# Eight cores, windowed attention: score products as three terms of 64 rows on alternating row halves, in place of two terms of 128 rows

## The chip, the cores and the metric

One Trainium2 chip, all 8 cores, one launch. Each core computes its own 512 of the 4096 tokens of the result, and for that the whole first attention layer over all tokens, each with its tokens turned round so that its own come first. The metric is device time in microseconds of the slowest core.

## The reference

Two transformer layers over 4096 tokens of 256 features, each an attention and a feed-forward part with a layer norm behind each. The change is in the first attention, whose scores are these (8 heads of 64, windows of 128 tokens, each query window looking at the key windows before, at and after it):

```python
bq = to_buckets(qk) * dh ** (-0.5)
bk = _look_around(to_buckets(qk), -1.0)
bv = _look_around(to_buckets(v), -1.0)
...
bq = bq * jnp.cos(qf) * qs + _rotate_half(bq) * jnp.sin(qf) * qs
inv_s = 1.0 / scale
bk = bk * jnp.cos(freqs) * inv_s + _rotate_half(bk) * jnp.sin(freqs) * inv_s
sim = jnp.einsum('bwie,bwje->bwij', bq, bk)
...
attn = jax.nn.softmax(sim, axis=-1)
out = jnp.einsum('bwij,bwje->bwie', attn, bv)
```

## The kernel before, in words

`windowed_attention` (L196 on) goes over a ring of 34 positions (32 windows and one more at each end). At position n it has the keys and values of block n, and scores them against the query windows n-1, n and n+1. The four engines run hand-written programs in the same steps, `for i in STEPS`, with i from -6 to 35: x is normalised and turned 5 positions ahead, projected to queries, keys and values 4 ahead, keys are turned 2 ahead, queries 2 ahead, scores made at i, probabilities applied to values at i-2 and projected out at i-3. All waits are semaphores with constants.

Products that need nearly full precision are made from values split in two parts: `high`, the value rounded to the fp32r type (by ScalarE, a cast), and `low`, the rest (by VectorE, value minus high). high x high + high x low + low x high is then the product; low x low is left out.

- Projection (`project`, L365): 12 matmuls of 128x512 in three terms. Weighing (`weigh`, L436): plain f32, 3 products of 128x65 for each head, each of which the trace shows as two matmuls. Output projection (`project_out`, L448): 12 of 128x256. Turning (`turn_rows` L370, `turn_out` L404, `turn_x` L352): transposes of 128x128.
- Scores (`score`, L421): one call per position and pair of heads. The heads of a pair lie in PSUM banks 0 and 1 of `p_scores`. For each head there are two matmuls over all 128 rows: the weights are `keys`, with the high part of the head's keys in its own 64 partitions and their low part in the other 64. The moving operand is first `queries_high`, which holds the high part of the head's queries in both halves (high x high and low x high in one), and then `queries_low`, which holds the low part in the head's own half and zeros in the other. Full positions have 384 moving columns (three windows); the first two and last two positions have 128 or 256.
- ScalarE (`keys_part` L492, `queries_part` L499 and L504) therefore casts each head's half apart and copies each half of the queries across; VectorE (L563, L573) subtracts each half apart; GpSimd zeroes `queries_low` once (L301).
- The order in a step on TensorE: score pair 0, turn out, weigh heads 0 to 3, score pair 1, project out, turn keys, score pair 2, weigh heads 4 and 5, turn x, score pair 3, turn queries, weigh heads 6 and 7, project. Each score call waits for the exponential of the pair before it (`exps`), since `p_scores` has one copy. ScalarE's order in a step: values, exponential 0, out part, exponential 1, keys part, exponentials 2 and 3, queries part, x part.

In the second layer's attention (`attention`, L2055 and L2071) the scores are bf16 matmuls of 112 rows, and the probabilities are applied with four matmuls at a time, each on its own strip of 32 array columns (`tile_position=(0, STRIP*s)`); L2079 transposes the result on the whole array.

Of the kernel before, what the change touches and what calls it, by code (L numbers as in the profile page):

```python
# [6 lines left out]
ALU = mybir.AluOpType  # L7
ACT = mybir.ActivationFunctionType
AX = mybir.AxisListType
F32 = mybir.dt.float32  # L10
F32R = mybir.dt.float32r
# [3 lines left out]
P = 128  # L15
# [9 lines left out]
PAIRS = L0_HEADS*L0_HD//P  # L25
# [166 lines left out]
def windowed_attention(nc, D, X, sums, moments, moments_after, inv_dev, totals, w_high, w_low, out_high, out_low):  # L192
# [4 lines left out]
    with ExitStack() as ctx:  # L197
        def sb(name, shape, dt=F32): return ctx.enter_context(nc.sbuf_tensor(name, shape, dt))
        def psum(name, shape, dt=F32): return ctx.enter_context(nc.psum_tensor(name, shape, dt))
        def sem(name): return ctx.enter_context(nc.semaphore(name))  # L200
# [14 lines left out]
        query_rows = sb("f_queries", [P, 2, INNER])  # L215


        keys = sb("f_key_parts", [P, 3, PAIRS, 2, P], F32R)
        queries_high = sb("queries_high", [P, PAIRS, 2, 3, P], F32R)
        queries_low = sb("queries_low", [P, PAIRS, 2, 3, P], F32R)  # L220
        own = lambda head: slice(64*head, 64*head+64)
        other = lambda head: own(1-head)
        probs = sb("f_probs", [P, 4, L0_HEADS, 3, P])
        values = sb("f_values", [P, VALUE_SLOTS, L0_HEADS, E])
        inv_total = sb("f_inv_total", [P, L0_HEADS])
# [6 lines left out]
        p_turn = psum("pf_turn", [P, PAIRS, P])  # L232
        p_scores = psum("pf_scores", [P, 2, 512])
# [6 lines left out]
        cleared = sem("l_cleared")  # L240
# [13 lines left out]
        keys_high_ready = sem("l_keys_high")  # L254
        keys_low_ready = sem("l_keys_low")
        queries_turned = sem("l_queries_turned")
        queries_high_ready = sem("l_queries_high")
        queries_low_ready = sem("l_queries_low")
        queries_repeated = sem("l_queries_repeated")
        scored = sem("l_scored")  # L260
        exps = sem("l_exps")
        masked = sem("l_masked")
# [35 lines left out]
        def _(pool):  # L298

            pool.memset(values[:, :, :, L0_HD:E], 1.0).then_inc(cleared, 1)  # L300
            pool.memset(queries_low[:, :, :, :, :].bitcast(F32), 0.0).then_inc(cleared, 1)  # L301
            def add_halves(rows, first):

                by_half = lambda a: a.rearrange("p (h s e) -> p h s e", s=2, e=L0_HD//2)
# [15 lines left out]
            for i in STEPS:  # L320
                if is_position(i-1): mask(i-1, 1)
                n = i+3
# [11 lines left out]
                n = i+5  # L334
# [9 lines left out]
        def _(pe):  # L344
# [61 lines left out]
            def score(n, pair):  # L406
                ws = windows_of(n)
                if pair == 0:

                    pe.wait_ge(keys_high_ready, n+1)  # L410
                    pe.wait_ge(keys_low_ready, n+1)
                    pe.wait_ge(queries_repeated, 2*ws[-1])
                    pe.wait_ge(queries_low_ready, ws[-1])

                if 4*n+pair: pe.wait_ge(exps, 4*n+pair)
                slots = sorted(w%3 for w in ws)
                q = slice(slots[0]*P, (slots[-1]+1)*P)

                for head in range(2):
                    for m, queries in enumerate((queries_high, queries_low)):  # L420
                        mm = pe.matmul(p_scores[:, head, q], keys[:, n%3, pair, head, :],  # L421
                                queries[:, pair, head].rearrange("p s q -> p (s q)")[:, q], start=m == 0, stop=m == 1)
                mm.then_inc(scored, 1)
            def weigh(w, heads):
                if heads[0] == 0:
# [41 lines left out]
        def _(act):  # L467
# [19 lines left out]
            def keys_part(n):  # L487
                act.wait_ge(keys_turned, n+1)

                if n >= 3: act.wait_ge(scored, 4*(n-2))  # L490
                for head in range(2):
                    ins = act.copy(keys[own(head), n%3, :, head, :], p_turn[own(head)])  # L492
                ins.then_inc(keys_high_ready, 1)
            def queries_part(w):
                act.wait_ge(queries_turned, w)

                if w >= 4: act.wait_ge(scored, 4*(w-1))
                for head in range(2):
                    ins = act.copy(queries_high[own(head), :, head, w%3, :], p_turn[own(head)])  # L499
                ins.then_inc(queries_high_ready, 1)  # L500

                act.wait_ge(queries_high_ready, w)
                for head in range(2):
                    act.copy(queries_high[other(head), :, head, w%3, :],  # L504
                            queries_high[own(head), :, head, w%3, :].bitcast(F32)).then_inc(queries_repeated, 1)
            def out_part(w):
                act.wait_ge(outs_turned, w)

# [14 lines left out]
        def _(dve):  # L523
# [34 lines left out]
            def keys_part(n):  # L558
                dve.wait_ge(keys_high_ready, n+1)

                if n >= 3: dve.wait_ge(scored, 4*(n-2))
                for head in range(2):
                    ins = dve.tensor_tensor(keys[other(head), n%3, :, head, :], p_turn[own(head)],  # L563
                            keys[own(head), n%3, :, head, :].bitcast(F32), ALU.subtract)
                ins.then_inc(keys_low_ready, 1)
            def queries_part(w):
                dve.wait_ge(queries_high_ready, w)

                if w == 1: dve.wait_ge(cleared, 2)

                if w >= 4: dve.wait_ge(scored, 4*(w-1))
                for head in range(2):
                    ins = dve.tensor_tensor(queries_low[own(head), :, head, w%3, :], p_turn[own(head)],  # L573
                            queries_high[own(head), :, head, w%3, :].bitcast(F32), ALU.subtract)
                ins.then_inc(queries_low_ready, 1)
            def out_part(w):
                dve.wait_ge(out_high_ready, w)

# [1751 lines left out]
```

## Time and profile before

| | us |
|---|---|
| median of 3 runs | 1178.68 |
| lowest and highest run | 1178.44, 1319.99 |
| span of the profiled execution, slowest core (2) | 1176.9 |
| spans of the eight cores | 1167.9 to 1176.9 |
| TensorE busy in the span | 1040.9 (88%) |
| VectorE, ScalarE, GpSimd busy | 575.1, 667.1, 343.1 |

The profile is of one execution; its span runs from the first to the last instruction of a core. PE is TensorE, PEld its weight loads, DVE VectorE, ACT ScalarE, POOL GpSimd. The first attention layer takes from about 26 us to about 520 us of the span. A matmul's duration in the trace reaches from its start through the pipeline to its end, so consecutive ones overlap, and the distance between starts is the rate. Weight loads stand as rows of their own.

### The profile page before, as it was taken

What the parts mean: (1) busy time and instruction counts of PE and PEld (TensorE: products, weight loads), DVE (VectorE), ACT (ScalarE), POOL (GpSimd) and SP (SyncE); (2) the same over time, 40 slices, a digit from 0 to 9 for tenths busy, and PEclk for the clock granted to TensorE, in tenths of its full rate; (3) what the DMA queues carried; (4) which work ended last, traced back from release to release, by engine and by line L of the source; (5) the groups of instructions that cost most, each with busy time, mean ns of one, the idle gap of its engine ahead of it and who ended that gap; (6) DMA issues with size and microseconds to landing.
All of it is one profiled execution on the core that took longest, in us unless ns stands there. A gap on an engine that the chain in (4) does not pass through costs nothing. (4 is left out here: it accounts for less than half of the span.)

```text
span 1176.9 us, 17965 instructions; the slowest of 8 cores (1167.9 to 1176.9 us)
## 1 busy us (share of the span) xinstructions
PE 1040.9 (88%) x6848; PEld 780.5 (66%) x6848; DVE 575.1 (49%) x1187; ACT 667.1 (57%) x851; POOL 343.1 (29%) x353
## 2 busy tenths in 40 slices
PE   0689999999999999971999999797999999999485
PEld 0569999999999999870799899696323232322354
DVE  5665666666666665333565554498003113040286
ACT  1365565655555555312743553154898989898231
POOL 3456555555555555212210010033000000000031
PEclk9999999999999999885899999899999999999788
DMA  7100000000000000004000000048557364430000
GB/s 211 52 11 14 10 10 10 10 11 10 10 10 11 11 5 1 1 3 110 1 1 1 1 1 1 1 139 204 121 99 98 55 95 64 63 56 8 18 1 18
DMA packets 38822, 45.82 MB, mean 39 GB/s; under 512 B 4800, under 2 KB 30400, under 8 KB 38720
## 3 DMA queue, kind: packets, MB, share of 16 engines
q1 hardware_dynamic: 38720, 44.49, 18.3%
q8 instruction: 60, 0.98, 0.4%
q14 instruction: 42, 0.34, 0.1%
HBM read 36.87 MB, written 7.60 MB: 38 GB/s over the span
## 5 line engine op out<-in xcount | busy, mean ns | idle before, releaser
L2104 ACT ACTIVATE probs<-scores 128x1536 f32<-128x1536 f32 x171 | 239.2, 1448 | 21.7 <-PE scores L2055 13.8
L436 PE MATMUL pf_out<-f_values,f_probs 128*128 128x65 f32 x1536 | 184.5, 274 | 0.0
L436 PEld LDWEIGHTS pf_out<-f_values,f_probs 128*128 128x128 f32 x1536 | 183.3, 194 | 0.0
L480 ACT ACTIVATE f_probs<-pf_scores 128x768 f32<-128x768 f32 (+2 forms) x136 | 105.3, 774 | 132.4 <-PE pf_scores L421 128.6
L317 POOL TENSOR_TENSOR f_probs<-f_probs,seen 128x512 f32<-128x512 f32 x128 | 146.3, 1163 | 36.8 <-ACT f_probs L480 36.6
L2071 PE MATMUL out_strips<-probs,V_all 128*32 128x512 f32 x1024 | 136.4, 605 | 0.0
L2055 PE MATMUL scores<-query_rows,key_rows 112*128 112x512 bf16 x448 | 116.6, 382 | 0.0
L2055 PEld LDWEIGHTS scores<-query_rows,key_rows 112*128 112x128 bf16 x448 | 33.2, 97 | 119.0 <-ACT probs L2104 97.2
L421 PE MATMUL pf_scores<-queries_high,f_key_parts 128*128 128x384 f32 (+2 forms) x272 | 99.5, 368 | 9.3 <-ACT f_probs L480 6.7
L2115 DVE COPY strips<-out_strips 128x512 f32<-128x512 f32 x4 | 2.8, 691 | 197.6 <-PE out_strips L2071 197.6
L421 PE MATMUL pf_scores<-queries_low,f_key_parts 128*128 128x384 f32 (+2 forms) x272 | 90.3, 334 | 0.0
L1116 ACT ACTIVATE hidden<-p_h,b 128x512 f32<-128x512 f32 x64 | 44.2, 690 | 77.2 <-PE p_h L1069 76.4
L544 DVE TENSOR_TENSOR f_products<-pf_qk,f_turns 128x512 f32<-128x512 f32 x132 | 84.0, 682 | 2.2 <-PE pf_qk L365 2.0
L1459 POOL TENSOR_TENSOR X<-X 128x1024 f32<-128x1024 f32 x1 | 2.3, 2349 | 281.4 <-SPq L1440 281.4
L1145 DVE TENSOR_TENSOR h_low<-hidden,h_high 128x512 fp32r<-128x512 f32 x64 | 56.1, 877 | 48.2 <-ACT h_high L1119 47.4
L340 POOL TENSOR_TENSOR x_low<-x_whole,x_high 128x256 fp32r<-128x256 f32 x34 | 25.2, 742 | 165.6 <-issue 158.1
L1082 PE MATMUL p_y<-w_high,h_high 128*128 128x256 f32 x256 | 72.9, 285 | 0.0
L1082 PE MATMUL p_y<-w_low,h_high 128*128 128x256 f32 x256 | 72.4, 283 | 0.0
L1082 PE MATMUL p_y<-w_high,h_low 128*128 128x256 f32 x256 | 72.4, 283 | 0.0
L573 DVE TENSOR_TENSOR queries_low<-pf_turn,queries_high 64x512 fp32r<-64x512 f32 x64 | 44.1, 689 | 43.9 <-ACT queries_high L499 43.4
L421 PEld LDWEIGHTS pf_scores<-queries_high,f_key_parts 128*128 128x128 f32 x272 | 52.3, 192 | 17.4 <-ACT f_probs L480 9.7
L563 DVE TENSOR_TENSOR f_key_parts<-pf_turn,f_key_parts 64x512 fp32r<-64x512 f32 x68 | 46.9, 689 | 33.7 <-ACT f_key_parts L492 33.1
(221 smaller groups left out, 2201.4 us busy)
## 6 DMA issues: line engine op xcount, KB each, us to landing
key_rows<-k_parts SPq DMA_DIRECT2D x96, 128.0 KB, 5.2
k_parts<-parts SPq DMA_DIRECT2D x16, 384.0 KB, 5.2
f_turns<-in_turned SPq DMA_DIRECT2D x34, 128.0 KB, 2.1
X<-in_x SPq DMA_DIRECT2D x8, 512.0 KB, 11.1
query_rows<-q_parts SPq DMA_DIRECT2D x48, 64.0 KB
ffn_weights<-in_w SPq DMA_DIRECT2D x2, 1024.0 KB, 10.6
key_rows<-in_kpos SPq DMA_DIRECT2D x16, 128.0 KB, 3.2
slope_diag<-in_sdiag SPq DMA_DIRECT2D x4, 384.0 KB
```

What stands on the lines that cost most here:

```text
L317: pool.tensor_tensor(met, met, seen[:, side, table:table+1, :].to_broadcast([P, 4, P]), ALU.mult).then_inc(masked, 1)
L421: mm = pe.matmul(p_scores[:, head, q], keys[:, n%3, pair, head, :], queries[:, pair, head].rearrange("p s q -> p (s q)")[:, q], start=m == ...
L436: mm = pe.matmul(outs[:, h//4, h%4, :], probs[:, n%4, h, w%3, :], values[:, n%VALUE_SLOTS, h, :], start=b == 0, stop=b == 2, skip_group_ch ...
L480: act.activation(probs[:, n%4, 2*pair:2*pair+2, slots[0]:slots[-1]+1, :].rearrange("p h s q -> p h (s q)"), p_scores[:, :, slots[0]*P:(slo ...
L544: ins = dve.tensor_tensor(products[:, f, :].rearrange("p (h e) -> p h e", e=L0_HD), p_qk[:, :].rearrange("p (h e) -> p h e", e=L0_HD), tur ...
L563: ins = dve.tensor_tensor(keys[other(head), n%3, :, head, :], p_turn[own(head)], keys[own(head), n%3, :, head, :].bitcast(F32), ALU.subtract)
L1082: mm = pe.matmul(p_y[:, n%2, 0:DIM], a[:, c%2, m, t*P:t*P+P], b[:, m, :], start=i == 0, stop=i == len(terms)-1)
L1116: act.activation(hidden[:, n%2, :], p_h[:, n%3, :], ACT.Gelu, bias=b1[:, m:m+1]).then_inc(activated, 1)
L1145: dve.tensor_tensor(h_low[:, c%2, m, :], hidden[:, n%2, :], h_high[:, c%2, m, :].bitcast(F32), ALU.subtract).then_inc(h_low_ready, 1)
L2055: mm = pe.matmul(out, keys, before, start=True, stop=True)
L2071: mm = pe.matmul(out_strips[STRIP*s:STRIP*s+STRIP, quad%2, :], head_strip(V_all, t, STRIPS*quad+s), probs[:, unit//3%4, unit%3*BANK:(unit% ...
L2104: act.activation(probs[:, n%4, 0:(end-first)*BANK], scores[:, n%2, 0:end-first, :].rearrange("p a b -> p (a b)"), ACT.Exp).then_inc(exps_d ...
```

## The change

Keys and queries are stored as whole high and low arrays of 128 partitions, head 0 of a pair in partitions 0 to 63 and head 1 in 64 to 127. The score product becomes three terms (high x high, high x low, low x high), each over the 64 rows of a head, issued for the two heads in turn, with `tile_position=(64*head, 0)`. The repeated half of `queries_high`, the zeroed half of `queries_low` and the `queries_repeated` semaphore go; casts and subtractions cover 128 partitions at once.

```diff
-        keys = sb("f_key_parts", [P, 3, PAIRS, 2, P], F32R)
-        queries_high = sb("queries_high", [P, PAIRS, 2, 3, P], F32R)
-        queries_low = sb("queries_low", [P, PAIRS, 2, 3, P], F32R)
-        own = lambda head: slice(64*head, 64*head+64)
-        other = lambda head: own(1-head)
+        keys_high = sb("keys_high", [P, 3, PAIRS, P], F32R)
+        keys_low = sb("keys_low", [P, 3, PAIRS, P], F32R)
+        queries_high = sb("queries_high", [P, PAIRS, 3, P], F32R)
+        queries_low = sb("queries_low", [P, PAIRS, 3, P], F32R)
+        rows_of = lambda head: slice(64*head, 64*head+64)
...
-            pool.memset(queries_low[:, :, :, :, :].bitcast(F32), 0.0).then_inc(cleared, 1)
...
-                    pe.wait_ge(queries_repeated, 2*ws[-1])
+                    pe.wait_ge(queries_high_ready, ws[-1])
...
-                for head in range(2):
-                    for m, queries in enumerate((queries_high, queries_low)):
-                        mm = pe.matmul(p_scores[:, head, q], keys[:, n%3, pair, head, :],
-                                queries[:, pair, head].rearrange("p s q -> p (s q)")[:, q], start=m == 0, stop=m == 1)
+                terms = ((keys_high, queries_high), (keys_high, queries_low), (keys_low, queries_high))
+                for m, (keys, queries) in enumerate(terms):
+                    for head in range(2):
+                        mm = pe.matmul(p_scores[:, head, q], keys[rows_of(head), n%3, pair, :],
+                                queries[rows_of(head), pair].rearrange("p s q -> p (s q)")[:, q], start=m == 0,
+                                stop=m == len(terms)-1, tile_position=(64*head, 0))
...
-                for head in range(2):
-                    ins = act.copy(keys[own(head), n%3, :, head, :], p_turn[own(head)])
-                ins.then_inc(keys_high_ready, 1)
+                act.copy(keys_high[:, n%3], p_turn[:, :, :]).then_inc(keys_high_ready, 1)
...
-                for head in range(2):
-                    ins = act.copy(queries_high[own(head), :, head, w%3, :], p_turn[own(head)])
-                ins.then_inc(queries_high_ready, 1)
-
-                act.wait_ge(queries_high_ready, w)
-                for head in range(2):
-                    act.copy(queries_high[other(head), :, head, w%3, :],
-                            queries_high[own(head), :, head, w%3, :].bitcast(F32)).then_inc(queries_repeated, 1)
+                act.copy(queries_high[:, :, w%3, :], p_turn[:, :, :]).then_inc(queries_high_ready, 1)
...
-                for head in range(2):
-                    ins = dve.tensor_tensor(keys[other(head), n%3, :, head, :], p_turn[own(head)],
-                            keys[own(head), n%3, :, head, :].bitcast(F32), ALU.subtract)
-                ins.then_inc(keys_low_ready, 1)
+                dve.tensor_tensor(keys_low[:, n%3], p_turn[:, :, :], keys_high[:, n%3].bitcast(F32),
+                        ALU.subtract).then_inc(keys_low_ready, 1)
...
-                for head in range(2):
-                    ins = dve.tensor_tensor(queries_low[own(head), :, head, w%3, :], p_turn[own(head)],
-                            queries_high[own(head), :, head, w%3, :].bitcast(F32), ALU.subtract)
-                ins.then_inc(queries_low_ready, 1)
+                dve.tensor_tensor(queries_low[:, :, w%3, :], p_turn[:, :, :], queries_high[:, :, w%3, :].bitcast(F32),
+                        ALU.subtract).then_inc(queries_low_ready, 1)
```

Line numbers of the changed kernel are a few lower than before: `score`'s matmul is L420, the casts L491 and L496, the subtractions L553 and L559.

TensorE before, a full step, from the end of the projection through score pair 0 to the turning of the heads' output (`heads_out`). `pf_scores` is `p_scores`, `f_key_parts` is `keys`:

```order
L365 MATMUL pf_v<-w_qkv_high,x_low 128x512
L421 MATMUL pf_scores<-queries_high,f_key_parts 128x384 [waits l_queries_low,l_queries_repeated,l_exps,l_keys_low,l_keys_high]
L421 MATMUL pf_scores<-queries_low,f_key_parts 128x384
L421 MATMUL pf_scores<-queries_high,f_key_parts 128x384
L421 MATMUL pf_scores<-queries_low,f_key_parts 128x384
L404 MATMUL pf_turn<-f_ident,f_heads_out 128x128 [waits l_queries_low,l_queries_high,l_divided]
```

The same place in the changed kernel:

```order
L363 MATMUL pf_v<-w_qkv_high,x_low 128x512
L420 MATMUL pf_scores<-queries_high,keys_high 128x384 [waits l_queries_low,l_queries_high,l_exps,l_keys_low,l_keys_high]
L420 MATMUL pf_scores<-queries_high,keys_high 128x384
L420 MATMUL pf_scores<-queries_low,keys_high 128x384 x2
L420 MATMUL pf_scores<-queries_high,keys_low 128x384 x2
L402 MATMUL pf_turn<-f_ident,f_heads_out 128x128 [waits l_queries_low,l_queries_high,l_divided]
```

Nothing around the group has moved; the group has six matmuls for four, the heads in turn. (128x384 is the size of the output; the rows that are summed over are not in it.)

ScalarE before, from the values of one step to the first of the repeats:

```order
L473 COPY f_values<-pf_v 128x8x64 [waits l_weighed,l_v_ready]
L480 ACTIVATE f_probs<-pf_scores 128x768 [waits l_weighed,l_scored]
L510 CAST out_turned_high<-pf_turn 128x512 [waits l_projected,l_outs_turned]
L480 ACTIVATE f_probs<-pf_scores 128x768 [waits l_weighed,l_scored]
L492 CAST f_key_parts<-pf_turn 64x4x128 [waits l_scored,l_keys_turned]
L492 CAST f_key_parts<-pf_turn 64x4x128
L480 ACTIVATE f_probs<-pf_scores 128x768 [waits l_weighed,l_scored] x2
L499 CAST queries_high<-pf_turn 64x4x128 [waits l_scored,l_queries_turned]
L499 CAST queries_high<-pf_turn 64x4x128
L504 CAST queries_high<-queries_high 64x4x128 [waits l_queries_high]
```

The same step in the changed kernel:

```order
L473 COPY f_values<-pf_v 128x8x64 [waits l_weighed,l_v_ready]
L480 ACTIVATE f_probs<-pf_scores 128x768 [waits l_weighed,l_scored]
L501 CAST out_turned_high<-pf_turn 128x512 [waits l_projected,l_outs_turned]
L480 ACTIVATE f_probs<-pf_scores 128x768 [waits l_weighed,l_scored]
L491 CAST keys_high<-pf_turn 128x512 [waits l_scored,l_keys_turned]
L480 ACTIVATE f_probs<-pf_scores 128x768 [waits l_weighed,l_scored] x2
L496 CAST queries_high<-pf_turn 128x4x128 [waits l_scored,l_queries_turned]
L486 CAST x_high<-x_whole 128x256 [waits l_v_ready,l_whole_ready]
```

One cast stands where two stood, ahead of exponential 2 and behind exponential 3, and the two repeats are gone.

## Rows read from the trace of the kernel before

**Rows 1.** The page's header: the span of the slowest core.

```profile
span 1176.9 us, 17965 instructions; the slowest of 8 cores (1167.9 to 1176.9 us)
```

**Rows 2.** Windows: length, busy PE, PEld, DVE, ACT, POOL (instructions), granted clock, DMA share, GB/s.

```profile
100.00:400.00 300.00, 300.00 (x2186) 284.52 (x2185) 186.50 (x383) 173.19 (x277) 174.04 (x196) 1.00 0.04 11
```

**Rows 3.** Waits of TensorE, 100 to 520 us: total, times, longest.

```profile
PE pf_turn L404 <- DVE f_heads_out L589: 2.1, 3, 1.0
PE pf_scores L421 <- DVE queries_low L573: 1.9, 1, 1.9
```

**Rows 4.** Waits of TensorE, 20 to 100 us.

```profile
PE pf_scores L421 <- ACT f_probs L480: 6.7, 9, 2.0
PE pf_turn L370 <- DVE f_key_parts L563: 3.4, 2, 3.2
```

**Rows 5.** Timeline of TensorE, score pair 1: start, duration, engine, line, operation, tiles.

```profile
269.73 0.50 PE L436 MATMUL pf_out<-f_values,f_probs 128*128 128x65 f32 x3
...
270.29 0.34 PE L421 MATMUL pf_scores<-queries_low,f_key_parts 128*128 128x384 f32 x1
...
270.83 0.28 PE L448 MATMUL pf_x<-w_out_high,out_turned_high 128*128 128x256 f32 x1
...
284.32 0.34 PE L421 MATMUL pf_scores<-queries_low,f_key_parts 128*128 128x384 f32 x1
```

**Rows 6.** Timeline of TensorE, start of score pairs 2 and 0.

```profile
272.25 0.60 PE L370 MATMUL pf_turn<-f_ident,f_keys 128*128 128x128 f32 x4
...
272.87 0.34 PE L421 MATMUL pf_scores<-queries_low,f_key_parts 128*128 128x384 f32 x1
...
280.10 0.39 PE L365 MATMUL pf_v<-w_qkv_high,x_low 128*128 128x512 f32 x1
...
280.50 0.34 PE L421 MATMUL pf_scores<-queries_low,f_key_parts 128*128 128x384 f32 x1
```

**Rows 7.** Timeline of TensorE, start of score pair 3.

```profile
274.67 0.39 PE L352 MATMUL pf_x<-f_ident,f_xn 128*128 128x128 f32 x2
274.95 0.44 PE L421 MATMUL pf_scores<-queries_high,f_key_parts 128*128 128x384 f32 x1
275.23 0.34 PE L421 MATMUL pf_scores<-queries_low,f_key_parts 128*128 128x384 f32 x1
```

**Rows 8.** Timeline of ScalarE, 272.3 to 275.9 us.

```profile
272.89 1.18 ACT L492 CAST f_key_parts<-pf_turn 64x512 fp32r<-64x512 f32 x2 [1.05 <-PE pf_turn L370]
274.09 0.81 ACT L480 ACTIVATE f_probs<-pf_scores 128x768 f32<-128x768 f32 x1
```

**Rows 9.** Timeline of TensorE, a score group with 128 moving columns.

```profile
501.69 0.28 PE L421 MATMUL pf_scores<-queries_low,f_key_parts 128*128 128x128 f32 x1
...
501.91 0.27 PE L421 MATMUL pf_scores<-queries_low,f_key_parts 128*128 128x128 f32 x1
```

**Rows 10.** Timeline of TensorE, second layer; 128*32 is a matmul on one column strip.

```profile
901.06 0.61 PE L2071 MATMUL out_strips<-probs,V_all 128*32 128x512 f32 x4
901.61 0.66 PE L2079 MATMUL out_strips<-ident_all,strips 128*128 128x128 f32 x4
902.10 1.46 PE L2055 MATMUL scores<-query_rows,key_rows 112*128 112x512 bf16 x6
...
902.75 0.81 PE L2055 MATMUL scores<-query_rows,key_rows 112*128 112x512 bf16 x3
903.49 1.06 PE L2071 MATMUL out_strips<-probs,V_all 128*32 128x512 f32 x8
904.49 0.82 PE L2055 MATMUL scores<-query_rows,key_rows 112*128 112x512 bf16 x3
```

**Rows 11.** Groups by line: count, busy us, mean ns, idle before and its releaser.

```profile
L492 ACT CAST f_key_parts<-pf_turn 64x512 fp32r<-64x512 f32 x68 | 39.5, 581 | 31.7 <-PE pf_turn L370 31.3
L510 ACT CAST out_turned_high<-pf_turn 128x512 fp32r<-128x512 f32 x32 | 18.6, 580 | 11.9 <-PE pf_turn L404 11.9
L563 DVE TENSOR_TENSOR f_key_parts<-pf_turn,f_key_parts 64x512 fp32r<-64x512 f32 x68 | 46.9, 689 | 33.7 <-ACT f_key_parts L492 33.1
```

More of the change, by code:

```diff
@@ L258, in windowed_attention @@
         queries_low_ready = sem("l_queries_low")
-        queries_repeated = sem("l_queries_repeated")
         scored = sem("l_scored")
@@ L561, in keys_part @@
                 if n >= 3: dve.wait_ge(scored, 4*(n-2))
-                for head in range(2):
-                    ins = dve.tensor_tensor(keys[other(head), n%3, :, head, :], p_turn[own(head)],
-                            keys[own(head), n%3, :, head, :].bitcast(F32), ALU.subtract)
-                ins.then_inc(keys_low_ready, 1)
+                dve.tensor_tensor(keys_low[:, n%3], p_turn[:, :, :], keys_high[:, n%3].bitcast(F32),
+                        ALU.subtract).then_inc(keys_low_ready, 1)
             def queries_part(w):
                 dve.wait_ge(queries_high_ready, w)
-                if w == 1: dve.wait_ge(cleared, 2)
                 if w >= 4: dve.wait_ge(scored, 4*(w-1))
-                for head in range(2):
-                    ins = dve.tensor_tensor(queries_low[own(head), :, head, w%3, :], p_turn[own(head)],
-                            queries_high[own(head), :, head, w%3, :].bitcast(F32), ALU.subtract)
-                ins.then_inc(queries_low_ready, 1)
+                dve.tensor_tensor(queries_low[:, :, w%3, :], p_turn[:, :, :], queries_high[:, :, w%3, :].bitcast(F32),
+                        ALU.subtract).then_inc(queries_low_ready, 1)
             def out_part(w):
```

## The prediction

> **What bounds the kernel now.** I read first the header of the page and the windows over the first layer. The span of the profiled execution is 1176.9 us on its slowest core [rows 1]; the median of the runs is 1178.68, so about 1.8 us lie around the span, and I add them at the end. Between 100 and 400 us TensorE is busy for all of 300 us at a granted clock of 1.00, which is the 2.4 GHz level, and VectorE, ScalarE and GpSimd for 58 to 62% of it [rows 2]. The reader should see that this stage is TensorE's alone: the list of what TensorE waited for between 100 and 520 us has 4.0 us in it [rows 3]. The ramp, before 100 us, holds other waits: 6.7 us for exponentials, 3.4 us for the low parts of keys from VectorE [rows 4].
>
> So the change is priced on TensorE, by the distance between starts. (A matmul row's own duration covers its way through the pipeline; distances between starts are what adds up.) One step of the 34 is about 14.0 us long: the second matmul of the same group starts at 270.29 and again at 284.32 [rows 5]. It holds four score groups of 4 matmuls. Within a group the starts lie about 0.175 us apart (270.29 to 270.83 is three of them and 0.54), so four take 0.70 us. The first of a group differs by what stands ahead of it:
> - after a weighing (L436), third start 269.73 + 2x0.11 = 269.95, to the second score matmul at 270.29 is 0.34 where 0.11 + 0.175 = 0.285 would do [rows 5]: 0.055 more.
> - after the transposes of x, 274.67 + 0.11 = 274.78 to 275.23 is 0.45 against 0.285: 0.16 more [rows 7]. Here TensorE waits. ScalarE casts the keys from 272.89 to 274.07 in two halves, and only then runs the exponential of pair 2, 274.09 to 274.90 [rows 8]; the score group of pair 3 waits for that.
> - after the transposes of keys: four from 272.25, second score matmul at 272.87; less 0.175 that is 0.445 for four transposes and nothing more. After the projection: 280.10 + 0.23 + 0.175 = 280.505, and the row has 280.50 [rows 6].
>
> Two more prices of a weight load. With 128 columns moving, score matmuls should come every 0.06 us (a third of 0.175), but start 0.11 apart, 501.69, then two later 501.91 [rows 9]: they are bound by the load of their weights, which is 0.11 us for this type. A load that nothing hides costs about that too: at 274.95 the first of a group starts, its second 0.28 later, 0.105 + 0.175 [rows 7].
>
> **What TensorE does after.** Each group of 4 matmuls over 128 rows becomes 6 over 64 rows, two heads in turn: 3 rounds of two. Three costs decide.
>
> (1) The rounds. No row of before has two row halves at work. The nearest is the second layer, where four matmuls on four column strips go in rounds: a burst of two rounds takes 903.49 to 904.49, and from the second round's start at 901.06 to the next line's at 901.61 it is 0.55, which leaves 0.45 for the first round of four [rows 10]. Four starts share one round: the row at 901.06 has all four in 0.61 us of busy time, one after the other they would need four rounds. Ends: both heads at once, 3 x 0.175 = 0.525 us, or one after the other, 6 x 0.175 = 1.05 us. I take 0.525, the nearest row. Against 0.70 it saves 0.175.
>
> (2) The change of array shape, twice a group. The same rows price it. Three score matmuls of 512 columns take 0.65 (902.10 to 902.75), but 902.75 to the first strip matmul at 903.49 is 0.74: 0.09 more. Back: the second round's 0.55 is 0.10 more than the first's 0.45 [rows 10]. I take 0.095 for each, 0.19 a group. Ends: nothing, if halves of rows need no emptying of the array, and 0.15, a change with its bare f32 load, 0.10 + 0.05 at 901.61 [rows 10].
>
> (3) The load behind it. After strips, four transposes take 901.61 to 902.10 = 0.49 [rows 10], where four in the first layer take 0.44 [rows 6]: 0.05 more, so the load isn't hidden across the change. Plain f32 weights show 0.055 in [rows 5] too, and I take that; for the scores' weights it is 0.105. Ends: nothing and the load of both halves, 0.21.
>
> By the Trainium skill (TensorEngine Tiling (Array Packing), Key Properties), changing the tiling mode, not just the tile, drains TensorE; [rows 10] agree with their 0.09 and 0.10 us. This rule speaks against the change, and by it the sum is the one below; without it the first rival holds.
>
> The four groups of a step, after minus before:
> - weighing to output projection: in 0.095 + 0.055, rounds 0.525, out 0.095 + 0.105, together 0.875, against 0.055 + 0.71 = 0.765: +0.11
> - turning keys to weighing: in 0.095 + 0.105, rounds 0.525, out 0.095 + 0.055, together 0.875, against 0.70: +0.175
> - turning x to turning queries: 0.875, against 0.70 + 0.16 of waiting for ScalarE: +0.015. The wait goes, since the keys' cast is one of 0.58 us in place of two, and the load it left bare is counted.
> - projection to turning heads: 0.875 against 0.71: +0.165
>
> Together +0.465 us a step, 34 steps: +15.8 us. The 16 groups of 128 or 256 columns at the two ends (4 positions x 4 pairs) have starts 0.117 apart instead, so they save 0.12 where the others save 0.175: +0.9 us, left out.
>
> **The other engines.** ScalarE: a cast of half the partitions costs 581 ns, one of all 128 costs 580 (L510), so keys and queries each save one a step, 1.16 us, and the two repeats (L504) go as well. VectorE: two subtractions of 689 each become one, whose price I take as the same, since on ScalarE half the partitions cost as much as all: twice a step, 1.4 us less [rows 11]. Both are hidden: TensorE leaves no room in 100 to 400 us [rows 2]. The clearing of queries_low on GpSimd goes; it comes ahead of the stage's first tile, and the waits of the ramp that matter name ScalarE and VectorE [rows 4]: nothing. No DMA is moved. In the ramp, the chain transposes, cast, subtraction, next transposes gets 0.58 + 0.69 = 1.27 us shorter wherever TensorE waits for a low part. It does so twice in the ramp, 3.2 us and 0.2, and once for 1.9 after 100 us [rows 3, 4]; at most 1.27 + 0.2 + 1.27 = 2.7 us can go there. Some of the ramp's 6.7 us for exponentials, queued behind the same casts, may go too. Bounds 0 and 6; I take 3 us.
>
> Sum: 1176.9 + 15.8 - 3 = 1189.7 span, + 1.8 = 1191.5, say 1192 us.
>
> **Rivals.**
> 1. *No emptying between row shapes* (faster). Then both drains and the bare loads go, each group is 0.525: -0.185, -0.175, -0.335 (with the wait) and -0.185 = -0.88 a step, x 34 = -29.9, less 3: 1178.7 - 32.9 = 1146 us. For it: within the first layer, changes among matmuls of 65, 128, 384 and 512 columns cost nothing beyond a load [rows 5 to 7]. Against: the only rows with another array shape do pay, both ways [rows 10]. It decides from a shape change under about 0.05 us.
> 2. *The two halves' weight loads go one after the other.* Six loads at 0.11 and the last stream of 0.175 are 0.835, where I counted 0.105 + 0.525 = 0.63: +0.205 x 136 groups = +28 us, 1220 us. For it: a round of 0.175 is shorter than two loads of 0.11 [rows 9]. Against: the four loads of a strip round, though of 32 columns each, add nothing that shows between its two rounds [rows 10].
> 3. *The heads take turns: no overlap of halves* (slower; the change then doesn't do what it says). Rounds of 0.35: 120 full groups x 0.525 + 16 short ones x 0.35 = +68.6, 1261 us. For it: no row shows two row halves at work, and here both write all 128 output partitions, where strips write 32 each. Against: the order alternates halves and banks, and strips overlap fully. It decides as soon as a round costs over 0.25.
>
> The Trainium skill (TensorE: Matmul & The Clock Gate, Measured speedup vs the span model) reports four row tiles of 32 rows at 3.07 times one; no run here shows it yet. An estimate from that page for two halves would be near the 0.175 a round that I took.
>
> **How the numbers follow.** Forecast (both at once, shape changes paid) 0.42; rival 1 0.18; rival 2 0.15; rival 3 0.25. The bounds of (2) and (3), one at a time, put the forecast between 1172 (no bare loads: -0.16 in three groups and -0.105 in the fourth, x 34 = -20) and 1207 (0.15 a change: 8 x 0.055 x 34 = +15). The range takes in rival 1 at 1146 and reaches to 1263, just past rival 3's centre: about half of each lies outside, 0.2 together. A measurement of this kernel tells about 2%, 23.6 us, so under 1155.1 is faster and over 1202.3 slower. Faster: most of rival 1, 0.16. Same: most of the forecast, and a partial rival 1, 0.42. Slower: rivals 2 and 3 and a tail of the forecast, 0.42.
>
> **What would show it.** In the profile after: a step of about 14.5 us; within a group six starts in three close pairs (a few ns) 0.175 apart; from the last pair to the next line 0.27 or more; from the line before, 0.1 to 0.2 more than now; no wait of pair 3 for ScalarE. Six starts evenly 0.175 apart mean rival 3, pairs 0.22 or more apart rival 2, and a group of 0.53 in all rival 1. I'd be wrong altogether if VectorE or ScalarE became the bound, which no row suggests, or if TensorE's granted clock left 1.00 in 100 to 400 us.

## The result and the profile after

Before: 1178.68 us. After: 1186.08 us (median of 5 runs, 1185.09 to 1286.4). The ratio is 1.0059, with a 95% interval of 1.0043 to 1.0075: 0.6% slower, which is inside the 2% that I called no change. In the run of 1286.4 us the cores of one die showed a lower granted clock than the others; such slow runs are left out of every ratio here. The page's header:

```profile
span 1184.1 us, 18311 instructions; the slowest of 8 cores (1175.2 to 1184.1 us)
```

The span grew by 7.2 us [rows 1]. The windows, 100 to 400 us of the slowest core, with the columns of [rows 2]:

```profile
100.00:400.00 300.00, 300.00 (x2260) 254.54 (x2260) 151.96 (x331) 116.92 (x186) 166.36 (x185) 1.00 0.03 10
```

TensorE is still busy for all of it at a granted clock of 1.00; ScalarE has fallen from 173 to 117 us and VectorE from 187 to 152, and nothing came of that in this stretch. What TensorE waited for, 20 to 100 us and then 100 to 530 us (total, times, longest):

```profile
PE pf_scores L420 <- ACT f_probs L480: 5.0, 7, 1.9
PE pf_turn L368 <- DVE keys_low L553: 1.3, 1, 1.3
```

```profile
PE pf_turn L402 <- DVE f_heads_out L574: 3.1, 4, 1.0
PE pf_x L448 <- ACT out_turned_high L501: 1.4, 1, 1.4
PE pf_scores L420 <- DVE queries_low L559: 0.4, 1, 0.4
```

Against [rows 3, 4], the waits for the low part of the keys went from 3.4 to 1.3 us and the single one for the low part of the queries from 1.9 to 0.4.

TensorE's timeline, score pair 1 and the same place a step later ("x2" is the two heads of a round, whose starts are 1 to 4 ns apart):

```profile
269.00 0.83 PE L436 MATMUL pf_out<-f_values,f_probs 128*128 128x65 f32 x6
269.76 0.44 PE L420 MATMUL pf_scores<-queries_high,keys_high 64*128 64x384 f32 x2
270.04 0.34 PE L420 MATMUL pf_scores<-queries_low,keys_high 64*128 64x384 f32 x2
270.22 0.33 PE L420 MATMUL pf_scores<-queries_high,keys_low 64*128 64x384 f32 x2
270.48 0.39 PE L448 MATMUL pf_x<-w_out_high,out_turned_high 128*128 128x256 f32 x1
270.71 0.28 PE L448 MATMUL pf_x<-w_out_low,out_turned_high 128*128 128x256 f32 x1
270.83 0.28 PE L448 MATMUL pf_x<-w_out_high,out_turned_low 128*128 128x256 f32 x1
...
284.63 0.34 PE L420 MATMUL pf_scores<-queries_low,keys_high 64*128 64x384 f32 x2
```

Three rounds of two take the place of four matmuls. The step is 284.63 - 270.04 = 14.59 us, where it was 14.03 [rows 5]. The rounds lie 0.18 apart, as the four did. The cost stands at the edges of the group:
- In: the last of the six weighings starts at 269.00 + 5 x 0.11 = 269.55, the first round 0.21 later, 0.10 more than the rate.
- The first round lasts 0.28 (269.76 to 270.04), 0.105 more than the others: a bare load of weights.
- Out: 270.22 to 270.48 is 0.26, 0.09 more than a round.
- The next line's first matmul lasts 0.23 (270.48 to 270.71) where its others take 0.12: the second bare load, 0.11.

Pairs 2 and 3:

```profile
272.55 0.44 PE L420 MATMUL pf_scores<-queries_high,keys_high 64*128 64x384 f32 x2
272.83 0.33 PE L420 MATMUL pf_scores<-queries_low,keys_high 64*128 64x384 f32 x2
273.00 0.34 PE L420 MATMUL pf_scores<-queries_high,keys_low 64*128 64x384 f32 x2
273.27 0.77 PE L436 MATMUL pf_out<-f_values,f_probs 128*128 128x65 f32 x5
...
274.66 0.39 PE L350 MATMUL pf_x<-f_ident,f_xn 128*128 128x128 f32 x2
274.98 0.44 PE L420 MATMUL pf_scores<-queries_high,keys_high 64*128 64x384 f32 x2
...
275.43 0.34 PE L420 MATMUL pf_scores<-queries_high,keys_low 64*128 64x384 f32 x2
275.70 0.66 PE L368 MATMUL pf_turn<-f_ident,f_queries 128*128 128x128 f32 x4
276.19 0.67 PE L436 MATMUL pf_out<-f_values,f_probs 128*128 128x65 f32 x5
```

Each group has the same two edges. Four transposes behind a group take 0.49 (275.70 to 276.19) against 0.44 [rows 6]: 0.05 for a bare load of plain f32.

**The account.** I took the starts of the exponentials from the traces of all 8 cores and averaged them over the cores, after minus before. The first exponential comes 3.1 us earlier. The next three steps give 2.7, the fourth costs 0.4, the 26 full steps cost 14.1 (26 x 0.544), the last three steps give 3.4, and the tail up to the last output projection costs 1.4: the stage ends 6.7 us later (-3.1 - 2.7 + 0.4 + 14.1 - 3.4 + 1.4). The other stages add 1.1. The sum is +7.9 in the cores' mean span; the slowest core has +7.2. What adds the other stages' 1.1 is open.

The end's 3.4 us have a place of their own. In the cores' mean the step with TensorE's wait for the queries' low part is 1.3 us shorter, the step behind it 2.8 us (13.8 to 11.0), and the last one 0.7 us longer. Timeline of TensorE **before**, with the wait in brackets:

```profile
476.08 0.41 PE L421 MATMUL pf_scores<-queries_high,f_key_parts 128*128 128x384 f32 x1 [1.86 <-DVE queries_low L573]
...
477.52 5.22 PE L436 MATMUL pf_out<-f_values,f_probs 128*128 128x65 f32 x24
```

The windows of that core have TensorE at half its granted clock behind that wait, the 1.2 GHz level (last column but two):

```profile
477.00:483.00 6.00, 6.00 (x31) 6.00 (x30) 0.69 (x1) 1.30 (x2) 0.00 (x0) 0.51 0.01 3
483.00:487.00 4.00, 4.00 (x19) 4.00 (x18) 0.27 (x1) 0.81 (x1) 1.94 (x2) 0.50 0.00 0
```

The same place **after**:

```profile
481.88 0.44 PE L420 MATMUL pf_scores<-queries_high,keys_high 64*128 64x384 f32 x2 [0.43 <-DVE queries_low L559]
...
483.10 2.79 PE L436 MATMUL pf_out<-f_values,f_probs 128*128 128x65 f32 x24
```

The 24 weighings take 2.79 us in place of 5.22. Six of the 8 cores had such a drop before at 475 to 478 us; cores 4 and 7 had the same wait of 1.86 us and no drop, and their step is 10.6 us long there where it is 13.8 to 15.4 on the six. After, no core has it. Two, 5 and 7, have a drop at 516 to 518 us instead, behind a wait of 1.03 us; their tail is 26.8 and 26.9 us long where it is 23.6 to 24.3 on the other six, and core 7 is the slowest.

### The profile page after: what moved, and what is told of

Read it like the earlier page. It is cut to its first block and busy times, and to the rows that moved or that the text cites. A ratio compares the mean times of both kernels' runs of the same rounds, so it can differ in the third digit from the quotient of the medians.

```text
span 1184.1 us, 18311 instructions; the slowest of 8 cores (1175.2 to 1184.1 us)
## 1 busy us (share of the span) xinstructions
PE 1052.3 (89%) x7120; PEld 748.8 (63%) x7120; DVE 526.4 (44%) x1121; ACT 586.7 (50%) x721; POOL 340.9 (29%) x352
## 5 line engine op out<-in xcount | busy, mean ns | idle before, releaser
L2089 ACT ACTIVATE probs<-scores 128x1536 f32<-128x1536 f32 x171 | 239.1, 1448 | 21.5 <-PE scores L2040 13.8
L436 PE MATMUL pf_out<-f_values,f_probs 128*128 128x65 f32 x1536 | 187.7, 276 | 0.0
L436 PEld LDWEIGHTS pf_out<-f_values,f_probs 128*128 128x128 f32 x1536 | 180.9, 194 | 8.0 <-issue 7.6
L473 ACT COPY f_values<-pf_v 128x512 f32<-128x512 f32 x34 | 20.0, 587 | 100.1 <-PE pf_v L363 100.1
L304 POOL TENSOR_TENSOR f_queries<-f_products 128x256 f32<-128x256 f32 x64 | 45.8, 736 | 67.9 <-DVE f_products L535 67.9
L420 PE MATMUL pf_scores<-queries_high,keys_high 64*128 64x384 f32 (+2 forms) x272 | 58.8, 429 | 5.6 <-ACT f_probs L480 5.0
L1054 PE MATMUL p_h<-n_x_high,w_high 128*128 128x512 f32 x128 | 51.5, 402 | 5.5 <-issue 2.9
L1024 POOL TENSOR_TENSOR normed<-normed,b 128x1024 f32<-128x1024 f32 x8 | 19.7, 2458 | 115.3 <-PE p_turn L1042 115.3
```

The lines of the kernel that those rows point to most:

```text
L304: yield pool.tensor_tensor(by_half(rows)[:, :, s], by_half(products[:, first, :])[:, :, s], by_half(products[:, first+1, :])[:, :, 1-s], A ...
L420: mm = pe.matmul(p_scores[:, head, q], keys[rows_of(head), n%3, pair, :], queries[rows_of(head), pair].rearrange("p s q -> p (s q)")[:, q] ...
L436: mm = pe.matmul(outs[:, h//4, h%4, :], probs[:, n%4, h, w%3, :], values[:, n%VALUE_SLOTS, h, :], start=b == 0, stop=b == 2, skip_group_ch ...
L1054: mm = pe.matmul(p_h[:, n%3, :], a[:, k, m*P:m*P+P], b[:, k, :], start=i == 0, stop=i == len(terms)-1)
L2089: act.activation(probs[:, n%4, 0:(end-first)*BANK], scores[:, n%2, 0:end-first, :].rearrange("p a b -> p (a b)"), ACT.Exp).then_inc(exps_d ...
```

## The experiments

Each ratio is against runs of the kernel before on the same chip (medians there 1180.02, 1181.92 and 1179.88 us in the three sets). "After" and "before" say which kernel an edit starts from.

### Do the two halves run together, and what does a round cost?

**heads_in_order** (after): the three matmuls of head 0, then the three of head 1.

```diff
-                for m, (keys, queries) in enumerate(terms):
-                    for head in range(2):
+                for head in range(2):
+                    for m, (keys, queries) in enumerate(terms):
```

> The changed kernel with the six matmuls of a group issued head by head (three terms of head 0, then three of head 1) in place of in turn; same work. Theory: two row halves overlap only when neighbours in issue order lie on different halves, so only the last term of head 0 and the first of head 1 share a round: 5 rounds in place of 3, +0.35 us in 120 full groups and +0.23 in 16 short ones, +46 us: about 1232 us, step 14.6 + 1.4 = 16.0 us. Rival: the halves don't depend on the order, 1186 us. Second rival: no sharing at the seam either, 6 rounds, 1254 us.

Measured: 1190.2 us, ratio 1.0081 (1.005 to 1.0112). The theory expected the overlap to be lost, and it fell. Timeline of TensorE:

```profile
281.45 0.45 PE L420 MATMUL pf_scores<-queries_high,keys_high 64*128 64x384 f32 x2
281.73 0.35 PE L420 MATMUL pf_scores<-queries_low,keys_high 64*128 64x384 f32 x2
281.91 0.34 PE L420 MATMUL pf_scores<-queries_high,keys_low 64*128 64x384 f32 x2
```

Head 1's first matmul starts 10 ns after head 0's first, ahead of the two matmuls of head 0 that stand between them in the program. By the Trainium skill (TensorE: Matmul & The Clock Gate, The mechanism) matmuls start and end strictly in the program's order; these rows differ, and the measurement decides.

**two_rounds** (after): the third term, low keys by high queries, is left out.

```diff
-                terms = ((keys_high, queries_high), (keys_high, queries_low), (keys_low, queries_high))
+                terms = ((keys_high, queries_high), (keys_high, queries_low))
```

> The changed kernel without its third term (low part of keys times high part of queries is left out): two rounds a group. Theory: a round costs its stream, 0.17 us with 384 columns and 0.115 with fewer: -0.17 x 120 - 0.115 x 16 = -22 us, about 1164 us, and the entry and exit of the group keep their 0.2 and 0.26 us. Rival: a good part of the 0.17 is the weight load, which the bare loads around the group would then also show, and less than 16 us go (over 1170 us).

Measured: 1172.7 us, ratio 0.9933 (0.9905 to 0.9961). In the profiled run the 26 full steps fell by 18.4 us, 0.707 a step or 0.177 a round, and the cores' mean span by 21. So a round of both heads costs what one matmul over 128 rows cost. The median alone, over 1170, would have spoken for the rival; it gives only 15 us back: in 6 of the 8 runs one or two cores ran some 10 us longer than the rest, at a mean granted clock of 0.945 to 0.948 against 0.955.

**far_in_turn** and **far_in_order** (after): each score matmul cut into three of 128 columns, 18 a group, once with the heads in turn (the lines below) and once nine of head 0, then nine of head 1.

```diff
+                    for c in range(slots[0], slots[-1]+1):
+                        for head in range(2):
+                            mm = pe.matmul(p_scores[:, head, c*P:c*P+P], keys[rows_of(head), n%3, pair, :],
+                                    queries[rows_of(head), pair, c], start=m == 0,
...
```

> The changed kernel with each matmul of 384 columns cut in three of 128 (18 in a group, the two heads in turn). Same sums. Theory: bound by the load of the weights, 0.11 us a round, 9 rounds: 1.03 us where 0.52 were, +0.5 us in 120 groups, +60 us, about 1247 us. Rival: the two halves' loads queue up where streams are short, 0.2 us a round, +150 us.

> The same 18 matmuls, but nine of head 0 and then nine of head 1, so that partners for a round lie nine apart in place of three. Theory (after heads_in_order: TensorE lets a half run ahead of instructions of the other, over a distance that nine matmuls and their loads don't exceed): within 10 us of the run in turn. Rival (the distance is short, a few instructions): of nine rounds of head 0 most run alone, up to +0.9 us a group more, +110 us over the run in turn.

Measured: 1244.34 us in turn (one run), 1377.2 us in order. The rival was right about the order. Timeline of TensorE in far_in_order, one group:

```profile
300.38 0.55 PE L421 MATMUL pf_scores<-queries_high,keys_high 64*128 64x128 f32 x3
300.77 0.49 PE L421 MATMUL pf_scores<-queries_low,keys_high 64*128 64x128 f32 x3
301.00 0.32 PE L421 MATMUL pf_scores<-queries_high,keys_high 64*128 64x128 f32 x1
301.10 0.27 PE L421 MATMUL pf_scores<-queries_high,keys_low 64*128 64x128 f32 x1
...
301.38 0.49 PE L421 MATMUL pf_scores<-queries_low,keys_high 64*128 64x128 f32 x3
301.72 0.49 PE L421 MATMUL pf_scores<-queries_high,keys_low 64*128 64x128 f32 x3
```

Six of head 0 run alone, head 1's first comes in at 301.00 when head 0 has three left, and then six of head 1 run alone. So a half started past three waiting matmuls of the other and, here, not past more. In heads_in_order a head had only three, which is why I take its order to have cost so little. In turn, nine rounds lie 0.11 apart, the load of one set of weights [rows 9], and a group takes 1.35 us against 0.92. Two halves' loads one after the other would have made that 0.22 a round. Hence loads of the two halves do go together. By the Trainium skill (TensorEngine Tiling (Array Packing), Key Properties) different tiles can execute loads and matmuls in parallel; the 0.11 agrees.

### What does a visit to the other array shape cost?

**visit_halves** and **visit_whole** (before): ahead of each group two extra matmuls of 16 columns, over the 64 rows of each head or over all 128. Their output is overwritten.

```diff
+                    pe.matmul(p_scores[:, head, q.start:q.start+16], keys[rows, n%3, pair, head, :],
+                            queries_high[rows, pair, head, slots[0], 0:16], start=True, stop=True,
+                            tile_position=(64*head, 0))
```

> The kernel before, with one round of two matmuls of 64 rows and 16 columns (one on each row half) ahead of each score group; their output is overwritten, so nothing of the result changes. It adds to each of 136 groups the way into row halves and back. Theory (shape changes and bare loads cost): 0.095 + 0.105 + 0.01 in, 0.095 + 0.105 back, 0.41 us a group, +56 us: about 1234 us. Rival (shape changes are free, only the added loads cost): one round at 0.11, +15 us, 1194 us.

> Control of the run with visits of 64 rows: the same two extra matmuls of 16 columns ahead of each group, but over all 128 rows, so without a change of shape; their output is overwritten. Theory: two loads of 0.11 us, 0.22 us a group, +30 us: about 1209 us, with no jump at the group's edges. Rival (an extra matmul ahead of a group costs as much whatever its shape): the same as the run with 64 rows, within 5 us.

Measured: 1233.15 us, ratio 1.0458 (1.0421 to 1.0495), for the halves; 1209.52 us, 1.0253 (1.0215 to 1.0291), for the whole. Timeline of TensorE behind the projection, visit_halves and then visit_whole:

```profile
272.82 0.40 PE L365 MATMUL pf_v<-w_qkv_high,x_low 128*128 128x512 f32 x1
273.14 0.28 PE L421 MATMUL pf_scores<-queries_high,f_key_parts 64*128 64x16 f32 x2
273.35 0.44 PE L426 MATMUL pf_scores<-queries_high,f_key_parts 128*128 128x384 f32 x1
273.63 0.34 PE L426 MATMUL pf_scores<-queries_low,f_key_parts 128*128 128x384 f32 x1
```

```profile
278.81 0.40 PE L365 MATMUL pf_v<-w_qkv_high,x_low 128*128 128x512 f32 x1
279.05 0.28 PE L420 MATMUL pf_scores<-queries_high,f_key_parts 128*128 128x16 f32 x2
279.19 0.42 PE L424 MATMUL pf_scores<-queries_high,f_key_parts 128*128 128x384 f32 x1
279.44 0.34 PE L424 MATMUL pf_scores<-queries_low,f_key_parts 128*128 128x384 f32 x1
```

From the last projection to the second score matmul it is 0.40 without extras [rows 6], 0.63 with whole ones and 0.81 with halves. So a visit costs 0.41 and two extra whole matmuls 0.23. Over the kernel the two differ by (1233.15 - 1209.52)/136 = 0.174 us a group, two changes of shape at about 0.09. Rival 1, no emptying, was wrong.

### Which part gave back the rest?

**split_halves** (after): the casts and subtractions one head at a time again; no repeats, no clearing. The cast of the keys, as one of the four:

```diff
-                act.copy(keys_high[:, n%3], p_turn[:, :, :]).then_inc(keys_high_ready, 1)
+                for head in range(2):
+                    ins = act.copy(keys_high[rows_of(head), n%3], p_turn[rows_of(head), :, :])
+                ins.then_inc(keys_high_ready, 1)
```

> The changed kernel with only its casts and subtractions undone: keys and queries are cast on ScalarE and subtracted on VectorE one head's 64 partitions after the other, as before (still without the repeats). Theory: what the ramp and the end gave back (first exponential 3.4 us earlier, first three steps 2.3 us shorter, the wait of 1.9 us at 476 us gone) comes from this shorter chain, so most of it is lost again: +4 to +9 us, about 1192 us, steady step unchanged at 14.6 us. Rival: the ramp gained from the repeats and the clearing that were dropped, and this run stays at 1186 us.

Measured: 1202.1 us, ratio 1.0181 (1.0165 to 1.0198), against 1.0059: the merged casts are worth 1.2%, some 14 us, more than either theory had. Full steps stay at 14.6. In the cores' mean the first exponential comes 3.4 us later than in the kernel after, the next three steps cost 2.5 more, the last three 4.8 and the tail 1.8. The timeline and windows of the end:

```profile
492.14 0.45 PE L420 MATMUL pf_scores<-queries_high,keys_high 64*128 64x384 f32 x2 [1.71 <-DVE queries_low L566]
...
493.40 5.18 PE L436 MATMUL pf_out<-f_values,f_probs 128*128 128x65 f32 x24
```

```profile
495.00:500.00 5.00, 5.00 (x24) 4.44 (x24) 0.00 (x0) 0.12 (x1) 0.00 (x0) 0.50 0.00 0
```

The wait for the queries' low part is back, and on six of the 8 cores the half clock behind it. The change is therefore two: the form of the score product, +1.8%, and the merged casts, -1.2%. That the repeats or the clearing alone had given the time back is refuted, since they stay out here. That the merged casts would give it with the repeats still in place is not shown, and the next run speaks against it.

**signal_each_half** (before): can the gain at the ends be had without the row halves? Each half's cast gets a signal of its own, so VectorE subtracts head 0's part while ScalarE casts head 1's.

```diff
-                    ins = act.copy(keys[own(head), n%3, :, head, :], p_turn[own(head)])
-                ins.then_inc(keys_high_ready, 1)
+                    act.copy(keys[own(head), n%3, :, head, :], p_turn[own(head)]).then_inc(keys_high_ready, 1)
...
-                dve.wait_ge(keys_high_ready, n+1)
...
+                    dve.wait_ge(keys_high_ready, 2*n+head+1)
```

> The kernel before, with its two casts of keys and of queries each signalled on its own, so that VectorE subtracts head 0 while ScalarE still casts head 1. Same work on every engine. Theory: the chain from transposes to low parts is 0.58 us shorter, which ends waits in the ramp (3.2 us at 49.7) and shortens the 1.9 us at 476: -1 to -3 us, and another -4 if the clock then stays at its upper level there: 1172 to 1177.5 us. Rival: those waits are limited by something else, 1178.7 us.

Measured: 1178.27 us, ratio 0.9967 (0.9955 to 0.9979): faster than both kernels, by little. Windows of its slowest core in the stretch where the kernel before has 0.51:

```profile
477.00:483.00 6.00, 6.00 (x38) 5.90 (x38) 0.77 (x2) 1.40 (x2) 0.00 (x0) 0.75 0.01 3
```

Its wait there is still 1.69 us, and the clock still falls, on all eight cores: for 3.4 us on five, 6.8 on one, 10.2 on two. What the wait ends with has changed, as the timeline shows:

```profile
475.24 1.26 ACT L502 CAST queries_high<-queries_high 64x512 fp32r<-64x512 f32 x2
476.71 0.66 PE L421 MATMUL pf_scores<-queries_high,f_key_parts 128*128 128x384 f32 x1 [1.69 <-ACT queries_high L502]
```

L502 is the pair of repeats, which end at 476.50. VectorE's low part is ready before them, so the shorter way to it gained 0.17 us and not 0.58. The repeats are a second chain of nearly the same length: in the kernel after they are gone and both merges count, 0.58 + 0.69 = 1.27 us, and the wait fell from 1.71 (split_halves) to 0.43.

**vector_casts_head1** (signal_each_half, with VectorE casting head 1's keys), to take the 0.16 us out of the step that pair 3 waits for ScalarE [rows 7, 8]:

```diff
+                dve.tensor_copy(keys[own(1), n%3, :, 1, :], p_turn[own(1)]).then_inc(keys_high_dve, 1)
```

> The kernel of the run signal_each_half, and VectorE casts head 1's half of the keys itself (one more operation of 0.69 us a step on VectorE, one less of 0.58 on ScalarE). Theory: the 0.16 us that TensorE waits in each full step for exponential 2, queued behind the keys' second cast, goes: 29 x 0.16 = -4.6 us on top of the run before it, so 1168 to 1173 us, step 13.9 us. Rival: VectorE's extra operation delays the low parts of the keys, the turning of the queries waits for them, and the step stays at 14.0 us or grows.

Measured: 1179.06 us, ratio 0.9986 (0.9976 to 0.9996). The 26 full steps fell by 1.4 us against signal_each_half, 0.05 a step and not 0.16. Its timeline (lines are one higher than before) shows why:

```profile
274.30 1.39 DVE L564 TENSOR_TENSOR f_key_parts<-pf_turn,f_key_parts 64x512 fp32r<-64x512 f32 x2
274.82 0.39 PE L353 MATMUL pf_x<-f_ident,f_xn 128*128 128x128 f32 x2
274.96 0.42 PE L422 MATMUL pf_scores<-queries_high,f_key_parts 128*128 128x384 f32 x1
...
275.57 0.33 PE L422 MATMUL pf_scores<-queries_low,f_key_parts 128*128 128x384 f32 x1
275.84 0.63 PE L371 MATMUL pf_turn<-f_ident,f_queries 128*128 128x128 f32 x4
```

Pair 3 no longer waits: it starts 0.14 behind the first transpose of x, where it was 0.28 [rows 7]. But the queries are turned 0.27 behind the group's last matmul, 0.10 more than the rate, because VectorE ends the keys' low part only at 275.69. The rival held in the main: VectorE's extra operation took back most of what ScalarE gave.

**weigh_first** (before) and **weigh_first_each_half** (signal_each_half): at the last position but two, weighings go ahead of the group that waits 1.86 us, and VectorE divides earlier.

```diff
+                if i == RING-3: weigh(i-2, range(0, 4))
                 if is_position(i): score(i, 0)
```

> The kernel before, with one move at the end of the stage: in the first step without a projection ahead of it (position 31) TensorE weighs heads 0 to 3 before score pair 0, and VectorE divides window 28 before it makes the low part of the last queries. Same work. Theory: the 1.9 us wait for that low part at 476 us is what lets the clock fall to its lower level for 10 us on six of eight cores (the step is 15.4 us there, 10.6 on the two cores whose clock stayed up). The wait becomes about 1.1 us for the division, the clock stays up more often: -1 us for sure, -5 us where the drop goes, 1173 to 1177 us. Rival: the drop comes anyway, as the 1.1 us or the next waits are enough, and 1177.5 to 1179 us are measured.

> Both edits that kept the order of the score products and shortened waits: the kernel of signal_each_half with the move of weigh_first. Theory: the two add up, -4 us (measured for the first) and -1 to -5: 1170 to 1174 us, and faster than both kernels of the study. Rival: the first already took what the second can give, as both act on the same wait at 476 us: 1175 us or more.

Measured: 1179.14 us, ratio 0.9996 (0.9984 to 1.0008), and 1177.72 us, 0.998 (0.9968 to 0.9992). In both the rival held: no gain beyond what the signals give. In weigh_first the wait of 1.86 us became one of 1.1 ahead of the weighings; the clock was still at the half level for 3 to 7 us on six cores, and on two it did not fall there. The last three steps are 1.8 us shorter in the cores' mean, and the mean span only 0.2. So moving this one wait brings little, and whether one without any wait there would keep the level was not tried.

## Why the prediction was right, step by step, and where it was off

I forecast 1192 us and no change; it was 1186.08. The mechanism was right in the group, and off at the two ends of the stage. In the cores' mean span the forecast of 15.8 - 3 = +12.8 us became +7.9: 3.7 less because only 26 steps are full, 2.0 more because a full step costs more, 4.4 less at the two ends, 1.1 more in the other stages. That the dearer step made up for part of the rest is luck.

- **Rounds at 0.175, both heads at once**: right. 0.174 in the group, 0.177 by two_rounds. Rival 3 was excluded by the first row of after. Its counter-argument, that the order alternates the heads, wasn't needed: heads_in_order pairs them too.
- **Shape change 0.095 each way**: right. 0.10 in, 0.09 out; visit_halves and visit_whole give 0.174 for both. The row of another layer with another tile shape [rows 10] carried over, and that is what decided against rival 1.
- **Bare loads**: off beside the weighing, on both sides. For the scores' weights 0.105 was right, but I counted only the 0.055 of [rows 5] behind a weighing, where it is 0.105 like everywhere else. I also read that 0.055 as a price of plain f32 weights, and it stands ahead of the scores' weights. For the weighing's own weights I took it too, near the 0.05 of the transposes, and it is 0.10: twelve weighings behind a group take 1.55 us, behind transposes 1.45, as these rows of after show.

```profile
477.29 1.55 PE L436 MATMUL pf_out<-f_values,f_probs 128*128 128x65 f32 x12
...
480.00 1.45 PE L436 MATMUL pf_out<-f_values,f_probs 128*128 128x65 f32 x12
```

By groups, forecast and measured: weighing to output projection +0.11, +0.16; turning keys to weighing +0.175, +0.22; turning x to turning queries +0.015, +0.01; projection to turning heads +0.165, +0.16. The sum was +0.465 a step, and it is +0.55 (0.544 in the mean of the 26 steps). Two groups of before stand in it with 0.71 and two with 0.70; that is 0.02 a step and changes nothing. In rival 1 the first group should have been -0.24, as its 0.055 goes as well: 1144 us in place of 1146.
- **Rival 2, loads one after another**: wrong, by the 0.11 us rounds of far_in_turn.
- **34 steps at the full rate**: off. Only 26 steps are full; the first four and the last three are set by other things as well. 26 x 0.465 = 12.1 where I had 15.8; with the true step it is 14.1.
- **Ramp and end, 3 us inside bounds of 0 and 6**: too small, and outside its bounds. Up to the fourth step alone it is 3.1 + 2.7 = 5.8 us, and the end gives 3.4 more, less 1.4 in the tail. I priced the waits that the list showed, and missed that behind one of them, the 1.86 us at 476.08, six cores ran for 7 to 10 us at the half clock. The wait for the queries is in [rows 3]; the clock behind it was in the trace, and [rows 2], which I priced from, end at 400 us.
- **The wait of pair 3 for ScalarE goes, but nothing is gained by it**: right, +0.01 in that group.

## What to carry to other kernels

Two row halves of TensorE really work at once, but only what is saved in rounds counts: three rounds for four matmuls save 0.175 us a group, and entering and leaving the shape costs 0.19 of emptying plus up to two bare loads of 0.105. By these numbers a block of half-row matmuls must save more than about 0.4 us. Gathering several groups in one shape would spread that cost, which no run here tried; else leave them whole. Merge operations of half the partitions on ScalarE and VectorE wherever a layout permits: they cost as much as whole ones (casts 581 and 580 ns, subtractions 689 and 691). Look first for a second chain that ends at the same wait, as the repeats did. Such waits count most at the ends of a stage, where one of under 2 us was followed by 3 to 10 us at half clock on most cores.

## What the runs showed of the hardware that I had not expected

- Matmuls on different row halves are not started in the program's order: 10 ns after the first, with two of the other half between (heads_in_order), but only once three were left of nine (far_in_order, 1.97 us a group against 1.35 in turn).
- In far_in_order the mean granted clock of the cores is 0.911 to 0.935, where far_in_turn has 0.952 to 0.962; of its 133 us, (1.97 - 1.35) x 136 = 84 are in the groups, and the rest I put down to the clock without having tested it.
- TensorE's granted clock fell beside waits of 1.86 us (before), 1.69 (signal_each_half), 1.71 (split_halves) and 1.1 (weigh_first), and not beside 0.43 (after). But cores 4 and 7 of before had the 1.86 and cores 3 and 7 of split_halves the 1.71, and kept their level there, while on core 3 of split_halves it fell for 10.2 us beside a wait of 0.55 (at 512.5 us). So the length of the one wait doesn't decide it, and why some cores keep the level is left open.
